# Spline stage: line functions of VectorE and three of ScalarE's moved to GpSimd, table fetched two blocks ahead

**Profile.** One profiled execution on the slowest core, in us unless ns is written; L12 is line 12 of the kernel. 1 busy time (PEld: TensorE's weight loads), 2 busy tenths in 40 slices (PEclk: granted clock), 3 DMA queues, 4 the chain that ended last, 5 costly groups with the idle time before them and its releaser, 6 DMA issues. The chain is left out here.

```text
span 4989.6 us, 78356 instructions
## 1 busy us (share of the span) xinstructions
PE 3977.8 (80%) x22959; PEld 2469.2 (49%) x22959; DVE 2735.4 (55%) x8220; ACT 2227.9 (45%) x5351; POOL 1147.5 (23%) x1640
## 2 busy tenths in 40 slices
PE   7999994888883999579999999983377776586593
PEld 4555551333332555346666666641367676264352
DVE  0566665334432223246666666647499998364363
ACT  2555653333341333144544454441377776243241
POOL 0333330000003312312222222210411112311633
PEclk8999997678776999789999999995699999797796
DMA  3300000222110211110000000001111111100232
GB/s 117 106 0 0 0 0 4 57 46 57 47 20 25 60 43 53 41 51 1 1 1 1 1 1 1 1 11 34 50 48 48 48 48 40 38 2 7 84 88 68
DMA packets 253298, 167.82 MB, mean 34 GB/s; under 512 B 125649, under 2 KB 232578, under 8 KB 252162
## 3 DMA queue, kind: packets, MB, share of 16 engines
q1 hardware_dynamic: 216194, 109.34, 7.8%
q0 software_dynamic: 20736, 48.07, 3.2%
q10 hardware_dynamic: 16128, 7.35, 0.5%
HBM read 108.25 MB, written 71.09 MB: 36 GB/s over the span
## 5 line engine op out<-in xcount | busy, mean ns | idle before, releaser
L2600 ACT ACTIVATE spl_line<-spl_hn,spl_dicept,spl_dslope 128x128 f32<-128x128 f32 x1008 | 399.9, 480 | 90.7 <-ACT spl_y L2588 56.3
L2559 PE MATMUL psum<-spl_table,spl_part 128*128 128x128 f32 x3584 | 440.1, 283 | 0.0
L2559 PEld LDWEIGHTS psum<-spl_table,spl_part 128*128 128x128 f32 x3584 | 430.8, 200 | 0.2 <-issue 0.2
L2655 DVE SCALAR_TENSOR_TENSOR spl_part<-spl_hn,spl_line 128x128 f32<-128x128 f32 x1792 | 370.9, 282 | 0.1
L1778 PE MATMUL psum<-at_both 128*128 128x128 f32 (+2 forms) x1536 | 329.7, 358 | 0.2 <-DVE at_bent L1899 0.2
L1096 DVE TENSOR_REDUCE at_qk<-psum 128x2 f32<-128x742 f32 x192 | 178.5, 931 | 266.6 <-PE psum L958 265.5
L438 POOL TENSOR_SCALAR at_probs<-at_probs,at_inverse 128x371 f32<-128x371 f32 x384 | 219.6, 594 | 393.7 <-DVE at_inverse L594 393.7
L1922 POOL TENSOR_SCALAR at_probs<-at_probs,at_inverse 128x128 f32<-128x128 f32 (+2 forms) x384 | 194.3, 519 | 466.9 <-DVE at_inverse L1886 459.4
L1778 PEld LDWEIGHTS psum<-at_both 128*128 128x128 f32 x1536 | 246.0, 190 | 111.0 <-issue 56.1
L555 ACT ACTIVATE at_probs<-at_probs,at_negmax 128x371 f32<-128x371 f32 x384 | 228.9, 597 | 157.3 <-DVE at_negmax L583 157.3
L1815 ACT ACTIVATE at_both<-psum 128x256 f32<-128x256 f32 (+2 forms) x192 | 114.7, 597 | 402.3 <-DVE at_both L1864 402.3
(11 more groups left out here) (406 smaller groups left out, 8636.0 us busy)
## 6 DMA issues: line engine op xcount, KB each, us to landing
ex_xs<-part_x SPq DMA_DIRECT2D x224, 64.0 KB, 1.9
part_y<-ex_y SPq DMA_DIRECT2D x224, 64.0 KB
flat_qkv<-at_tok SPq DMA_DIRECT2D x48, 256.0 KB, 2.0
at_flat<-flat_qkv SPq DMA_DIRECT2D x96, 100.0 KB, 2.4
part_x<-in_zeros SPq DMA_DIRECT2D x4, 1792.0 KB, 15.8
sorted_x<-in_zeros SPq DMA_DIRECT2D x4, 1792.0 KB, 35.2
spl_xs<-sorted_x SPq DMA_DIRECT2D x112, 64.0 KB, 1.7
sorted_y<-spl_y ACTq DMA_DIRECT2D x112, 64.0 KB, 1.5
```

Of the source, the lines that this page charges most:

```text
L2559: mm = nc.tensor.matmul(Y[k % 2][:, 0:P], part[:, k % 2, g, :], table[:, k, P:2 * P], start=(at == 0), stop=(at == GRID - 1))
L2600: nc.scalar.activation(line[:, k % 2, g, :], hn[:, k % 2, :], ACT.Identity, scale=dslope[:, k % 2, g:g + 1], bias=dicept[:, k % 2, g:g + 1 ...
L2655: nc.vector.scalar_tensor_tensor(out=part[:, j, g, :], in0=hn[:, j, :], scalar=g / GRID, in1=line[:, j, g, :], op0=ALU.is_ge, op1=ALU.mult ...
```

**Starting point.**

| what | before |
|---|---|
| median of 3 runs | 4991.09 us (4987.57 to 4994.03) |
| the profiled execution, timed by itself | 4991.38 us |
| its span in the trace | 4989.6 us |
| TensorE busy over the span | 3977.8 us (80%) |
| VectorE busy over the span | 2735.4 us (55%) |
| ScalarE busy over the span | 2227.9 us (45%) |
| GpSimd busy over the span | 1147.5 us (23%) |
| spline lines on ScalarE (L2600), 1008 of them | 399.9 us busy, 480 ns each |
| spline lines on VectorE (L2645), 784 | 210.5 us busy, 355 ns each |
| spline parts on VectorE (L2655), 1792 | 370.9 us busy, 282 ns each |
| table fetches on GpSimd (L2517), 112 | 107.7 us busy, 962 ns each |

**Task.**

```python
tidx = best_c * TPC + local_best
h = jnp.einsum('nd,nhd->nh', xf, Wd[tidx])
hn = jax.nn.sigmoid(h)
idx = jnp.clip((hn * GRID).astype(jnp.int32), 0, GRID - 1)
base = jnp.take_along_axis(spline_bases[tidx], idx[..., None], axis=-1)[..., 0]
slope = jnp.take_along_axis(spline_slopes[tidx], idx[..., None], axis=-1)[..., 0]
local_pos = hn * GRID - idx.astype(h.dtype)
hs = base + slope * local_pos
y = jnp.einsum('nh,ndh->nd', hs, Wu[tidx]) * scale[tidx][:, None]
```

**Change tried.** Line functions 6 to 15 of each block are made on GpSimd, lines 0 to 5 on ScalarE, and none on VectorE. VectorE waits for each of GpSimd's lines by itself before it makes that part. GpSimd fetches three tables at the start; after the lines of block n it issues the fetch for block n + 2. Everything else stays.

```diff
-        NACT = 9
+        NACT = 6
+        NPOOL = GRID - NACT
         ORDER = list(range(NACT, GRID)) + list(range(NACT))
...
-            for n in range(NBLK):
+            def fetch(n):
                 if n >= R:
                     pool.wait_ge(y_kept, n - R + 3)
                 nc.gpsimd.indirect_dma_start(
                     table[:, n % R, :], None, dram["tile_rows"],
                     bass.IndirectOffsetOnAxis(ap=chip.table_row[:, n:n + 1], axis=0)).then_inc(table_in[n % R], 16)
+
+            for n in range(R - 1):
+                fetch(n)
+            for n in range(NBLK):
+                pool.wait_ge(coef, CO * n + CO)
+                pool.wait_ge(hn_ready, n + 2)
+                pool.wait_ge(part_done, GRID * n + GRID)
+                for g in range(NACT, GRID):
+                    nc.gpsimd.tensor_scalar(line[:, n % 2, g, :], hn[:, n % 2, :], dslope[:, n % 2, g:g + 1],
+                                            dicept[:, n % 2, g:g + 1], ALU.mult, ALU.add).then_inc(pool_line, 1)
+                if R - 1 <= n + R - 2 < NBLK:
+                    fetch(n + R - 2)
...
-                    for g in range(NACT, GRID):
-                        ins = nc.vector.tensor_scalar(line[:, j, g, :], hn[:, j, :], dslope[:, j, g:g + 1],
-                                                      dicept[:, j, g:g + 1], ALU.mult, ALU.add)
-                    ins.then_inc(dve_line, 1)
                     if there(k, kind):
                         coefficients(*ahead(i, k))
                     dve.wait_ge(y_done, n + 1)
-                    dve.wait_ge(dve_line, n + 1)
                     for g in ORDER:
                         if g < NACT:
                             dve.wait_ge(line_done, NACT * n + g + 1)
+                        else:
+                            dve.wait_ge(pool_line, NPOOL * n + g - NACT + 1)
```

More of the change, by code:

```diff
@@ L2487, in spline_stage @@
         line_done = sem("line_done")
-        dve_line = sem("dve_line")
+        pool_line = sem("pool_line")
         part_done = sem("part_done")
```

**Predicted.** GpSimd was taken as the spline stage's new bound: ten lines at 3.9 us plus a 1.3 us fetch make 5.2 us a block, 0.64 under 5.84, or 70 us over 112 blocks. Predicted 4922 us, range 4872 to 5015 us.

**After the run.** Slower: a run takes 1.8% more time than it did.

The changed kernel takes 5081.54 us (median of 4 runs, 5079.13 to 5084.18) beside 4992.2 us for the kernel before in the same comparison: a ratio of 1.0182, with a 95% interval of 1.0166 to 1.0197. It is slower by 89 us. Nearly all of it lies in the spline stage, whose last output falls 86.6 us later in the trace (4307.4 against 4220.8 us); the large groups of the other stages stand as they were.

What follows compares the result with a forecast made beforehand.

Steps and rivals of the forecast that it cites:

- VectorE bounds the stage before the change: Spline stage: VectorE busy for 637 of about 654 us, so it sets the 5.84 us a block.
- GpSimd bounds it afterwards: Spline stage after the change: GpSimd's ten lines and fetch take 5.2 us a block, above VectorE's about 4.0 us.
- its fetch then stands in series with its lines: GpSimd, each block: an indirect fetch of 0.975 us plus about 0.3 us of issue adds 1.3 us to the lines.
- the price of one GpSimd line: GpSimd's lines in the spline stage: estimated at 0.39 us each, 3.9 us for ten.
- a forecast gain of 0.64 us a block: Spline stage: a block takes 5.2 us, 0.64 less than 5.84; times 112 that is 70 us.
- the old row: GpSimd's nearest rows before the change: 128x128 TENSOR_SCALARs of 0.36 us busy each, the basis for 0.39 us.
- The other side: Slower case: sharing with VectorE's two-input parts makes a line 0.50 us, a block 6.3 us, kernel near 5043 us; slower 0.23.
- this wait costs nothing: VectorE, spline stage: table comes one block later but is wanted only after the parts of the block between; no wait counted.
- the loop of ScalarE and TensorE: Spline stage: the loop through ScalarE would shrink to about 4.5 us a block, with TensorE's own work near that.

**Why the prediction was wrong.**

**The main cause.** The change moved the bound of the spline stage from VectorE to GpSimd, and GpSimd's ten line functions and one fetch take longer than VectorE's whole block did: ten lines of 0.538 us, a fetch of 1.03 us and the gaps make 6.6 us a block in the trace. From the first output of the stage to the last a block took 6.56 us, against 5.77 us before. Over 112 blocks that is 89 us; the kernel went from 4992.2 to 5081.5 us.

**What held.** The prediction said that VectorE bounds the stage before the change, that GpSimd bounds it afterwards, and that its fetch then stands in series with its lines. The trace shows all three: in the same 654 us GpSimd went from 105 to 634 us busy and VectorE from 637 to 477. The fetch with its gap took 1.03 + 0.16 = 1.19 us, where 1.3 us had been taken.

**The step that failed: the price of one GpSimd line.** The prediction took 0.39 us from a 128-column operation of 0.36 us in another stage; the line took 602.2/1120 = 0.538 us. Ten lines thus cost 5.4 us instead of 3.9 us, and a forecast gain of 0.64 us a block became a loss of 0.79 us. Two things were missing, each shown with the other held as it was. A pointer scalar is a factor or an addend that the instruction takes from a 128x1 column in place of a constant; "sharing" is the delay of GpSimd's lines beside VectorE's parts, which read two tiles in SBUF.

- *A second pointer scalar.* The row that the price came from has one pointer scalar and a constant; the new line has two. With VectorE's parts reading only one tile in SBUF, a GpSimd line took 0.266 us with two constants, 0.350 us with one pointer scalar and 0.435 us with two, so each costs about 0.085 us. The 0.36 us of the old row is thus about the price with one. With the parts left as they were, taking both pointer scalars away brought the kernel from 5081.5 to 4929.0 us; one pointer scalar with the parts left as they were was not run. The prediction saw the second scalar, but with the sharing allowed only 0.03 us for it.
- *The SBUF shared with VectorE's two-input parts.* In one block of the changed kernel a line took 0.438 us while VectorE was idle and 0.67 to 0.71 us beside its parts. When the parts read their copy of `hn` from PSUM, and so only one tile in SBUF, a line averaged 0.435 us and the kernel took 4969.5 us, 112 us less than the change. The Trainium skill says it in "GPSIMD Engine Reference", section "Specifications": GpSimd's SBUF interfaces are shared with VectorE, with contention when a VectorE instruction has two SBUF inputs. The trace agrees, with 0.27 us lost on a line that lies wholly beside the parts and 0.10 us on the mean line.

The line cost 0.178 us more than the 0.36 us of the old row: 0.075 us of it (0.435 - 0.36) is there without sharing, with the second pointer scalar, and 0.103 us (0.538 - 0.435) goes away with the sharing.

**The other side was named, with the right mechanism.** The prediction's sentence on how it could come out slower had a line at 0.50 us for sharing and 5043 us. Its range ended at 5015 us. The line took 0.538 us. The only row that it named for work beside VectorE was a wider operation in another stage, 0.704 us for 384 columns, where VectorE does mixed work; here VectorE runs 16 two-input parts in every block, and in the stage itself GpSimd had only issued fetches, so no row there gave the price of a line beside them. The range thus left out a rival that the prediction had named itself.

**A wait that looked guilty and is not.** In the changed kernel VectorE waits 162 us in the stage, behind its first block, for the table that is now fetched two blocks ahead. But GpSimd, which issues that fetch behind its lines, was idle only 5.0 us ahead of all its lines, and 0.9 us of that for the coefficients made from the table, so the lines practically never came later for it. In keeping with that, with eight lines instead of ten on GpSimd, and the fetch where it was, the kernel took 4979.1 us, 102 us less. The prediction's judgement that this wait costs nothing stands, though there is such a wait.

**What remains of the idea.** Two variants of the changed kernel that compute the whole spline end a little ahead of the kernel before: with the parts reading `hn` from PSUM 4969.5 us (ratio 0.996), with eight lines on GpSimd 4979.1 us (0.998). The faster ones leave out intercepts or slopes and show only what the time would be: without sharing and with one pointer scalar 4888.0 us, with none 4894.7 us (one run). There the lines no longer set the time. They differ by 0.84 us a block, and yet in both traces GpSimd begins its lines every 4.7 to 5.1 us, in the same rhythm, 19.3 us for four blocks, which is 4.8 us a block. The prediction took about 4.5 us for the loop of ScalarE and TensorE, and these kernels have a second sigmoid of 0.27 us a block on ScalarE besides. That this loop sets their time is argued and not shown; which of its waits ends last was not tested.

**What to carry to other kernels.**

Before work is moved to GpSimd, price it there with its own operands: count the pointer scalars, and take a row in which VectorE does what it will do beside it. Then add up the receiving engine's whole block, fetches included, and compare that with the block of the engine that is relieved. An engine with no idle ahead of its work is the first suspect for the bound, whatever waits the other engines show. To be sure, take work off it: two lines fewer took 102 us off the changed kernel. With one pointer scalar and no sharing GpSimd had only 23.5 us of idle ahead of its lines, and yet lines shorter by 0.84 us a block brought no time.

**What the runs showed of the hardware that was not expected.**

- A pointer scalar on a GpSimd TENSOR_SCALAR of 128x128 cost 0.085 us here, a third of the 0.266 us that the operation took with constants.
- Sharing slows VectorE too, when its parts read two tiles in SBUF. Its 1792 parts took 370.9 us before, 427.6 us in the changed kernel, 466.9 us beside lines with constants, and 366.1 us when they read `hn` from PSUM beside the same GpSimd lines. A GpSimd line beside the parts took 0.27 us more than alone, about as long as one part (a median of 0.279 us).
- Some operations took very long beside the other engine. With the parts on PSUM the 128x16 TENSOR_SCALAR that makes the slopes had a median of 1688 ns, against 165 ns before, while the 128x128 parts were not slowed:

```profile
L2642 DVE TENSOR_SCALAR spl_slope<-spl_table x112: 161/1688/2022, 3561.9 to 4183.6; 128x16 f32<-128x16 f32 x112
```

In the other direction, a GpSimd line with constants that began beside VectorE's parts took 1.77 us in one block, and the longest 2.89 us, against a median of 0.32 us. Why some took so long and others not was not tried.
